# A four-layer graph network on one core: the third layer's sum by relation (25 quads dense, digits in pairs, eight groups ahead) and the marks of the last hop in two places

## The chip, the core and the metric

The kernel runs on one core of a Trainium2 chip. Its engines work side by side and meet only at semaphores: TensorE (PE, with its weight loads as PEld), VectorE (DVE), ScalarE (ACT), GpSimd (POOL) and SyncE (SP, which here only issues DMAs). The metric is the device time of one execution, in microseconds (us).

## What is computed

Four graph layers over 3125 nodes of 128 features and 100000 edges, each with a residual and a layer norm around it:

```
x = norm(x + L0(x))   # three hops: H = spmm(H), weights 1/sqrt(deg) at both ends
x = norm(x + L1(x))   # four-head attention, at most 8 neighbours per row and head
x = norm(x + L2(x))   # sum over edges of weight * x[src] @ W_neigh, + x @ W_self + b
x = norm(x + L3(x))   # 8 relations:
    h   = einsum('nd,rdo->rno', x, W_rel); agg[dst] += h[edge_type, src]
    out = relu(x @ W_self.T + b + agg / max(deg, 1))
```

The edges come sorted by destination. They are cut into 261 groups of 384 (three chunks of 128). All edges of a group end in a window of 16 nodes that begins at the group's base.

## The kernel before

**Adjacency (`add_and_turn`).** A dense matrix of edge counts `adj` (25 tiles of 128 nodes by 3200) is built group by group: DVE makes one-hot tiles (L527, L529), PE multiplies them, ACT puts the counts into `adj`. For the first `DENSE_TYPED` groups the same loop also makes *codes*: DVE one more one-hot (L533), ACT two scaled ones (L613), PE three more matmuls (L594), ACT one more copy (L621), and SP stores the codes of each *quad* of four groups. A code holds, for one source node and one window place, the count of edges of each of the 8 relations, two bits each.

**Three hops (`propagate`).** Each hop makes 25 tiles, each from 25 matmuls into one of five `acc` buffers (L1001). DVE reduces a tile (L1058), scales it, and in the first two hops splits it into three bf16 parts. DVE also makes 25 *marks* for the attention, one tile of 128x3200 int16 each (`make_mark`, L1066 and L1068): one beside every fifth tile of hops one and two (10 in all), and one beside each of the first 15 tiles of the last hop. SP stores each mark to memory (L976). There is one `mark` buffer, so `make_mark` waits until the mark before it is stored (`marks_out`). In the last hop the second parts buffer `h1` is free, but for its first two thirds, which hold the rows `xin`.

**Sum by relation (`typed_sum`), the last stage but one.** Groups are summed in two ways, side by side:
- *Dense*: for 23 quads (92 groups). SP loads a quad's codes. For each of 8 relations DVE takes a two-bit digit (`take`, L1804, named `weighted<-weighted` in the trace since it works in scratch), and ACT casts it into `whole` (L1791). PE then runs 25 steps of three matmuls each (L1891) against the three parts of x, and DVE adds the four results to `by_type` (`add_quad`, L1820). Digits alternate between two buffers, and so do `whole` and `product`.
- *Gathered*: for the other 169 groups. POOL issues three indirect DMAs each (L1775) into a ring of six groups of rows, DVE makes three one-hots (`make`, L1811), PE sums (L1880) and DVE adds (L1820).

The order is written out by hand: `after` says behind which of the 575 PE steps each gathered group is summed, evenly. DVE's list for a quad has slots: in slot s it takes digit s of the next quad, then adds the quad's gathered group s and makes the one-hots three groups on; the adds of the quad before stand in slot 2. Ahead of all this DVE takes the 8 digits of quad 0 and splits all of x into parts in four instructions of 128x3200 (`split`, L803 to L806). PE starts only behind that split.

Of the kernel before, what the change touches and what calls it, by code (L numbers as in the profile page):

```python
# [23 lines left out]
ds = bass.ds  # L24

P = 128
# [17 lines left out]

QUADS, QUAD = 23, 4
DENSE_TYPED = QUADS * QUAD
MOST = 3
CODES = QUAD * KEYS  # L50
# [868 lines left out]
def propagate(g, adj, deg, in_deg, x, att, w, a, h1):  # L919
# [5 lines left out]
    UN, HOPS = 5, 3  # L925
    PIECES = TILES // PIECE
    PW = PARTS * D
    EARLY = (HOPS - 1) * (TILES // UN) * MARKS_BESIDE
    with g.phase() as ctx:
        h = [g.sbuf(ctx, "hop_parts", [P, TILES, PW], BF16), h1]  # L930
# [5 lines left out]
        val = g.sbuf(ctx, "val", [P, D], F32)  # L936
        rest = g.sbuf(ctx, "rest", [P, D], F32)
        unused = g.sbuf(ctx, "unused", [P, NP], U8)
        mark = g.sbuf(ctx, "mark", [P, TILES, P], I16)
        negated, marked, marks_out = (g.sem(ctx, n) for n in ("negated", "marked", "marks_out"))  # L940
        excess = g.sbuf(ctx, "excess", [P, TILES], F32)
        exceeded = g.sbuf(ctx, "exceeded", [P, 1], F32)
        under_most = g.sbuf(ctx, "under_most", [P, 1], F32)
# [16 lines left out]
        @block.sync  # L960
        def _(sp):
            for q in range(PIECES - 1):
                sp.dma_start(xin[:, q * PIECE:(q + 1) * PIECE, :],
                             x[q * PIECE * P:(q + 1) * PIECE * P, :].rearrange("(t p) d -> p t d", p=P))\
                  .then_inc(loaded[q], 16)

            sp.wait_ge(cleared, 1)
            last = (PIECES - 1) * PIECE
            sp.dma_start(xin[:, last:FULL, :], x[last * P:FULL * P, :].rearrange("(t p) d -> p t d", p=P))\
              .then_inc(loaded[PIECES - 1], 16)  # L970
            sp.dma_start(xin[0:REST, FULL, :], x[FULL * P:NODES, :]).then_inc(loaded[PIECES - 1], 16)
            sp.dma_start(att.w[:, :], w).then_inc(w_loaded, 16)

            def store_marks(q):
                sp.wait_ge(marked, q + 1)
                sp.dma_start(g.marks[q * P:(q + 1) * P, :].rearrange("p (k c) -> p k c", c=P),  # L976
                             mark[:, :, :].bitcast(BF16)).then_inc(marks_out, 16)

            for q in range(EARLY):
                store_marks(q)  # L980
            sp.wait_ge(cleared, 2)
            load_rows(sp, x, xin, again)
            for q in range(EARLY, TILES):
                store_marks(q)
            sp.wait_ge(w_loaded, 16)
            sp.wait_ge(marks_out, 16 * TILES + 16)

        @block.tensor
        def _(pe):
# [43 lines left out]
        def _(dve):  # L1033
            step = Steps(dve, vec)
            dve.sem_inc(drained, UN)
            dve.sem_inc(marks_out, 16)
            nc.vector.memset(h[1][:, :, :].rearrange("p t d -> p (t d)").bitcast(U32)[:, FULL * D:TILES * D], 0)\
              .then_inc(cleared, 1)
            norm.start(step)
# [20 lines left out]
                ins.then_inc(drained, 1)  # L1060
                dve.wait_ge(drained, n + UN + 1)

            def make_mark(q, counts):

                dve.wait_ge(marks_out, q * 16 + 16)
                nc.vector.tensor_scalar(mark[:, :, :], counts, float(TOPK), -1.0, ALU.min, ALU.mult).then_inc(negated, 1)  # L1066
                dve.wait_ge(negated, q + 1)
                nc.vector.tensor_scalar(mark[:, :, :], mark[:, :, :], MARK, None, ALU.bitwise_and).then_inc(marked, 1)  # L1068

            for hop in range(HOPS - 1):  # L1070
                with dve.Fori(0, TILES // UN) as i:
                    step.enter(i, 4 * UN)
                    for b in range(UN):
                        t = i * UN + b
                        total(hop, i, b)
                        step(nc.vector.tensor_scalar(val[:, :], val[:, :], s2[:, ds(t, 1)], None, ALU.mult))
                        split(step, nc, lambda j: h[1 - hop % 2][:, ds(t, 1), j * D:(j + 1) * D], val[:, :],
                              rest[:, :]).then_inc(parts_ready, 1)
                        dve.wait_ge(parts_ready, t + hop * TILES + PIECES + 1)
                        if b < MARKS_BESIDE:  # L1080
                            q = i * MARKS_BESIDE + (hop * (TILES // UN) * MARKS_BESIDE + b)
                            make_mark(q, adj[:, :, ds(q * P, P)])
                    step.leave(TILES // UN)

            nc.vector.memset(h[1][:, :, :].rearrange("p t d -> p (t d)").bitcast(U32)[:, FULL * D:TILES * D], 0)\
# [3 lines left out]
            for t in range(TILES):  # L1089
                total(HOPS - 1, t // UN, t % UN)  # L1090
                if t == 0:
                    dve.wait_ge(again, 32)
                step(nc.vector.scalar_tensor_tensor(xin[:, t, :], val[:, :], s1[:, t:t + 1], xin[:, t, :],
                                                    ALU.mult, ALU.add))
                norm.take(t, xin[:, t, :])
                if EARLY + t < TILES:
                    make_mark(EARLY + t, adj[:, :, (EARLY + t) * P:(EARLY + t + 1) * P])
            norm.finish(dve, step, xin, res_ready)
            dve.wait_ge(res_ready, TILES)
            dve.wait_ge(over_summed, 2)  # L1100
# [624 lines left out]
def typed_sum(g, cols, x, acc, scratch):  # L1725
# [2 lines left out]

    nc = g.nc
    RING, UN, SLOTS = 6, 3, 2  # L1730
    width = TYPES * WIN
    gathers = list(range(DENSE_TYPED, GROUPS))
    N = len(gathers)
    STEPS = QUADS * TILES

    after = {}
    for k in range(N):
        after.setdefault(min(-(-(k + 1) * STEPS // N), STEPS) - 1, []).append(k)
    in_quad = [[k for st in range(q * TILES, (q + 1) * TILES) for k in after.get(st, [])] for q in range(QUADS)]
    with g.phase(gpsimd_transfers=True) as ctx:  # L1740
        whole = g.sbuf(ctx, "whole", [P, SLOTS, TILES, QUAD, TYPES, WIN], BF16)
# [7 lines left out]
            "p (t d) -> p t d", d=D)  # L1749
        product = [g.psum(ctx, "product", [P, 512], F32) for _ in range(2)]  # L1750
        sums = [g.psum(ctx, "sums", [P, 512], F32) for _ in range(UN)]
        x_loaded, x_split, vec = (g.sem(ctx, n) for n in ("x_loaded", "x_split", "vec"))
        taken, cast, multiplied = (g.sem(ctx, n) for n in ("taken", "cast", "multiplied"))
        code_in = [g.sem(ctx, "code_in") for _ in range(2)]
        hot_made, summed, added, tick = (g.sem(ctx, n) for n in ("hot_made", "summed", "added", "tick"))
# [3 lines left out]
        @block.sync  # L1759
        def _(sp):  # L1760
            sp.dma_start(code[0], g.codes[0:P, :]).then_inc(code_in[0], 16)
            sp.dma_start(rows_x, x.rearrange("(t p) d -> p t d", p=P)).then_inc(x_loaded, 16)
            for q in range(1, QUADS):
                if q >= 2:
                    sp.wait_ge(taken, (q - 1) * TYPES)
                sp.dma_start(code[q % 2], g.codes[q * P:(q + 1) * P, :]).then_inc(code_in[q % 2], 16)
# [14 lines left out]
        @block.scalar  # L1781
        def _(act):
            nc.scalar.preload_act_table(ACT.Copy)
            for q in range(QUADS):
                for r in range(TYPES):
                    if r == 0 and q == 1:
                        act.wait_ge(x_split, 1)
                    if r == 0 and q >= 2:
                        act.wait_ge(multiplied, q - 1)
                    act.wait_ge(taken, q * TYPES + r + 1)  # L1790
                    nc.scalar.copy(whole[:, q % 2, :, :, r, :].rearrange("p t g w -> p (t g) w"),  # L1791
                                   digit[r % 2].rearrange("p (a w) -> p a w", w=WIN)).then_inc(cast, 1)

        @block.vector
        def _(dve):
# [36 lines left out]
                    add(q * QUAD + j, product[q % 2][:, j * width:(j + 1) * width])  # L1832

            step = Steps(dve, vec)
            make(0)
            for r in range(TYPES):
                take(0, r)
                if r < UN - 1:
                    make(r + 1)
            dve.wait_ge(x_loaded, 16)  # L1840
            split(step, nc, lambda j: x_part[:, :, j, :], rows_x, rows_x).then_inc(x_split, 1)
            for q in range(QUADS):
                mine = in_quad[q]
                for s in range(max(len(mine), TYPES)):
                    if s == 2 and q >= 1:
                        add_quad(q - 1)
                    if s < TYPES and q + 1 < QUADS:
                        if s == 0 and q == 0:
                            dve.wait_ge(x_split, 1)
                        take(q + 1, s)  # L1850
                    if s < len(mine):
                        add_gathered(mine[s])
                        if mine[s] + UN < N:
                            make(mine[s] + UN)
# [5 lines left out]
        @block.tensor  # L1860
        def _(pe):

            count = 0
            for q in range(QUADS):
                mine = in_quad[q]
                for s in range(max(len(mine), TYPES)):
# [14 lines left out]
                                           start=(c == 0), stop=(c == CHUNKS - 1))  # L1881
                ins.then_inc(summed, 1)

            pe.wait_ge(x_split, 1)
            for q in range(QUADS):
                pe.wait_ge(cast, (q + 1) * TYPES)
                if q >= 2:
                    pe.wait_ge(added, added_by["quad", q - 2])
                for t in range(TILES):
                    for j in range(PARTS):  # L1890
                        ins = nc.tensor.matmul(product[q % 2][:, :], x_part[:, t, j, :],  # L1891
                                               whole[:, q % 2, t, :, :, :].rearrange("p g r w -> p (g r w)"),
                                               start=(t == 0 and j == 0), stop=(t == TILES - 1 and j == PARTS - 1))
                    if t == TILES - 1:
                        ins.then_inc(multiplied, 1)
                    for k in after.get(q * TILES + t, []):
                        sum_rows(k)
# [500 lines left out]
```

## Time and profile before

| | |
|---|---|
| Time, median of three runs | 3475.79 us (3471.16 to 3482.37) |
| The profiled execution | 3474.21 us, span 3472.5 us |
| PE busy in the span | 2264.7 us (65%) |
| DVE / ACT / POOL busy | 2076.8 / 1685.3 / 1767.7 us |
| Mean granted TensorE clock | 0.854 of full |
| `add_and_turn`'s loop | about 68 to 435 us |
| Last hop | 694 to 815 us |
| `typed_sum` | 2694 to 3373 us |

The profiled execution took 1.6 us less than the median. No engine is busy throughout; the kernel is a chain of stages, and each has to be read by itself.

### The profile page before, as it was taken

The page shows a single profiled execution, that of the slowest core. Times are in us where ns is not written, and L with a number is a line of the kernel's source. Part 1 is how long each engine was busy: PE and PEld are TensorE (multiplying, and loading weights), DVE is VectorE, ACT ScalarE, POOL GpSimd, SP SyncE. Part 2 cuts the span into 40 slices and gives each one's busy share as a digit, 9 for nine tenths or more (in the row PEclk, how much of TensorE's full clock was granted, in tenths as well). Part 3 has the DMA queues.
Part 4 walks back from the last instruction along what each step waited for, and adds up shares of the span by engine and source line. Part 5 has one row for each costly group of instructions (what it writes and reads, how often), then busy time and mean ns, then how long its engine had stood idle before and what let it go on. Part 6 is the DMA issues. An engine that isn't in the chain of part 4 may idle for free. (4 is left out here: it accounts for less than half of the span.)

```text
span 3472.5 us, 55511 instructions
## 1 busy us (share of the span) xinstructions
PE 2264.7 (65%) x14928; PEld 1395.4 (40%) x14929; DVE 2076.8 (60%) x6820; ACT 1685.3 (49%) x2872; POOL 1767.7 (51%) x1828
## 2 busy tenths in 40 slices
PE   3988869986665364166044001899997588787768
PEld 1444445553243232033033001677776354444437
DVE  7999955556756566175387316788863544444423
ACT  4965579000387486278100002888874444444411
POOL 2000000000477777777777772677760777777750
PEclk9999979998999698598555555999996799999988
DMA  1100010032144233134142112111111222222211
GB/s 39 73 30 2 2 39 38 38 132 96 54 127 137 60 118 118 32 108 122 28 132 79 21 17 69 47 51 52 52 48 40 86 65 65 66 64 65 65 54 32
DMA packets 109225, 222.23 MB, mean 64 GB/s; under 512 B 32357, under 2 KB 69486, under 8 KB 109014
## 3 DMA queue, kind: packets, MB, share of 16 engines
q1 hardware_dynamic: 52374, 148.14, 12.2%
q0 software_dynamic: 56256, 71.55, 8.5%
q8 instruction: 99, 1.62, 0.2%
q14 instruction: 112, 0.92, 0.1%
q10 hardware_dynamic: 384, 0.00, 0.0%
HBM read 182.21 MB, written 37.35 MB: 63 GB/s over the span
## 5 line engine op out<-in xcount | busy, mean ns | idle before, releaser
L1338 POOL DMA_INDIRECT rows<-ranked_rows,where x800 | 770.4, 963 | 250.5 <-issue 239.9
L1775 POOL DMA_INDIRECT rows<-x,source x507 | 513.6, 1013 | 255.2 <-issue 248.2
L1424 DVE MAX8 found_in<-keys 128x8 f32<-128x768 f32 (+1 forms) x400 | 372.3, 986 | 329.1 <-PE keys L1560 321.8
L1560 PE MATMUL keys<-diagonal,marks 128*128 128x128 bf16 x2500 | 231.9, 247 | 396.2 <-POOL diagonal L1313 234.8
L1891 PE MATMUL product<-whole,x_part 128*128 128x512 bf16 x1725 | 415.8, 388 | 84.7 <-DVE x_part L806 43.5
L1791 ACT CAST whole<-weighted 128x1600 bf16<-128x1600 uint16 x184 | 276.6, 1524 | 370.0 <-DVE weighted L1804 370.0
L2008 POOL DMA_INDIRECT rows<-x,spot x351 | 334.2, 952 | 158.5 <-issue 102.5
L1560 PEld LDWEIGHTS keys<-diagonal,marks 128*128 128x128 bf16 x2500 | 174.4, 110 | 455.7 <-POOL diagonal L1313 236.1
L1001 PE MATMUL acc<-hop_parts,adj 128*128 128x384 bf16 x1875 | 315.7, 332 | 42.2 <-DVE hop_parts L806 25.8
L1891 PEld LDWEIGHTS product<-whole,x_part 128*128 128x128 bf16 x1725 | 170.7, 100 | 262.7 <-ACT whole L1791 48.9
L1584 ACT ACTIVATE below<-score,their_scores 128x1664 bf16<-128x1664 f32 (+1 forms) x150 | 242.9, 1620 | 58.9 <-PE rank L1548 58.8
L1962 ACT ACTIVATE hot_low<-hot_plain,weight_part 128x128 bf16<-128x128 bf16 x864 | 265.1, 391 | 12.8 <-DVE hot_plain L2055 12.3
L1820 DVE TENSOR_TENSOR by_type<-by_type,sums 128x128 f32 x169 | 48.8, 289 | 355.7 <-PE sums L1880 340.1
L2127 PE MATMUL count<-hot_key,hot_low 128*128 128x400 bf16 x1296 | 247.9, 337 | 20.2 <-ACT hot_low L1962 12.9
L1001 PEld LDWEIGHTS acc<-hop_parts,adj 128*128 x1875 | 185.8, 99 | 171.8 <-issue 55.5
L527 DVE TENSOR_SCALAR hot_key<-keys_row,key 128x400 bf16<-128x400 int16 x783 | 249.7, 319 | 4.2 <-PEq L119 1.4
L1587 ACT ACTIVATE squares<-below 128x1664 bf16<-128x1664 bf16 (+1 forms) x150 | 230.4, 1536 | 4.7
L1536 PE MATMUL rank<-below,minus_half 128*128 128x512 bf16 (+1 forms) x525 | 201.2, 386 | 38.8 <-ACT squares L1587 38.6
L581 PE MATMUL count<-hot_key,hot_low 128*128 128x400 bf16 x783 | 175.2, 332 | 47.8 <-DVE hot_low L529 20.3
L1880 PE MATMUL sums<-hot,rows 128*128 128x128 f32 x1014 | 153.1, 289 | 76.3 <-DMA rows<-x,source 73.8
L1298 POOL MEMSET later<- 128x128 bf16 x1 | 0.2, 204 | 393.0 <-POOLq L119 393.0
L958 POOL MEMSET a_diag<- 128x8 f32 x1 | 0.1, 104 | 392.9 <-POOLq L119 392.9
(299 smaller groups left out, 4580.6 us busy)
## 6 DMA issues: line engine op xcount, KB each, us to landing
marks<-edge_marks SPq DMA_DIRECT2D x100, 800.0 KB, 4.4
edge_marks<-mark SPq DMA_DIRECT2D x25, 800.0 KB, 3.2
rows<-ranked_rows,where POOLq DMA_INDIRECT x800
type_codes<-code SPq DMA_DIRECT2D x23, 400.0 KB, 2.4
weighted<-type_codes SPq DMA_DIRECT2D x23, 400.0 KB, 3.1
rows<-x,source POOLq DMA_INDIRECT x507, 2.5
rows<-x,spot POOLq DMA_INDIRECT x351
score<-neighbour_scores SPq DMA_DIRECT2D x4, 832.0 KB, 5.3
```

Source lines behind the costliest of these rows:

```text
L527: nc.vector.tensor_scalar(hot_key[:, b, c, :], g.keys_row[:, 0:KEYS], key[:, n, c:c + 1], None, ALU.is_equal)
L1001: ins = nc.tensor.matmul(acc[b][:, :], adj[:, k, ds((i * UN + b) * P, P)], h[hop % 2][:, k, :], start=(k == 0), stop=(k == TILES - 1))
L1338: pool.indirect_dma_start(rows[:, h % 2, t, k, :], None, att.ranked[h], bass.IndirectOffsetOnAxis(ap=where[:, h, t, k:k + 1], axis=0))\
L1424: nc.vector.max(found_in[:, n % 2, p * TOPK:(p + 1) * TOPK], keys[p % 2][:, 0:(b - a) * P])\
L1560: ins = nc.tensor.matmul(keys[p % 2][:, (c - a) * P:(c - a + 1) * P], marks[:, n % RING, c, :], diagonal[:, h % 2, c, :].bitcast(BF16), st ...
L1584: nc.scalar.activation(below[:, m % 2, 0:n], score[:, lo * P:hi * P], ACT.Sign, scale=-1.0, bias=att.theirs[:, t, h:h + 1]).then_inc(signe ...
L1775: pool.indirect_dma_start(rows[:, k % RING, c, :], None, x, bass.IndirectOffsetOnAxis(ap=cols["source"][:, n, c:c + 1], axis=0))\
L1791: nc.scalar.copy(whole[:, q % 2, :, :, r, :].rearrange("p t g w -> p (t g) w"), digit[r % 2].rearrange("p (a w) -> p a w", w=WIN)).then_in ...
L1891: ins = nc.tensor.matmul(product[q % 2][:, :], x_part[:, t, j, :], whole[:, q % 2, t, :, :, :].rearrange("p g r w -> p (g r w)"), start=(t ...
L1962: ins = nc.scalar.activation(hot_low[:, j % PLACES, c, part, :], hot_plain[:, j % PLACES, c, :], ACT.Copy, scale=weight_part[:, part, ds(i ...
L2008: pool.indirect_dma_start(rows[:, j, c, :], None, x, bass.IndirectOffsetOnAxis(ap=spot[:, j, c:c + 1], axis=0))\
L2127: ins = nc.tensor.matmul(count[j % 2][:, :], hot_low[:, j % PLACES, c, part, :], hot_key[:, j % PLACES, c, :], start=(c == 0 and part == 0 ...
```

## The change

1. `QUADS` goes from 23 to 25: 100 groups are dense and 161 gathered.
2. In `typed_sum` eight gathered groups stand in front of the first quad (`FIRST`); the other 153 are spread over 625 PE steps.
3. Two digits are taken in each of the slots 0 to 3, in place of one in each of the slots 0 to 7.
4. x is loaded in five pieces and split piece by piece between the first digits; PE waits for each piece on its own.
5. In the last hop the marks alternate between the `mark` buffer and the unused third of `h1`, each with its own semaphore.

```diff
-QUADS, QUAD = 23, 4
+QUADS, QUAD = 25, 4
...
+    slot = lambda q: max(q - EARLY, 0) % 2
...
+        mark = [g.sbuf(ctx, "mark", [P, TILES, P], I16)[:, :, :],
+                h1[:, :, :].rearrange("p t d -> p (t d)")[:, 2 * TILES * D:3 * TILES * D].bitcast(I16)
+                .rearrange("p (k c) -> p k c", c=P)]
...
-                dve.wait_ge(marks_out, q * 16 + 16)
+            def make_mark(q, counts, place, stored):
+                dve.wait_ge(marks_out[place], stored)
...
+    FIRST = 8
...
-    for k in range(N):
-        after.setdefault(min(-(-(k + 1) * STEPS // N), STEPS) - 1, []).append(k)
+    for k in range(FIRST, N):
+        after.setdefault(min(-(-(k + 1 - FIRST) * STEPS // (N - FIRST)), STEPS) - 1, []).append(k)
...
-            sp.dma_start(rows_x, x.rearrange("(t p) d -> p t d", p=P)).then_inc(x_loaded, 16)
+            load_pieces(sp, x, rows_x, x_loaded)
...
-            make(0)
+            for k in range(UN):
+                make(k)
             for r in range(TYPES):
                 take(0, r)
-                if r < UN - 1:
-                    make(r + 1)
-            dve.wait_ge(x_loaded, 16)
-            split(step, nc, lambda j: x_part[:, :, j, :], rows_x, rows_x).then_inc(x_split, 1)
+                if r < TILES // PIECE:
+                    a, b = r * PIECE, (r + 1) * PIECE
+                    dve.wait_ge(x_loaded[r], 16)
+                    split(step, nc, lambda j: x_part[:, a:b, j, :], rows_x[:, a:b, :], rows_x[:, a:b, :])\
+                        .then_inc(x_split, 1)
+            for k in range(FIRST):
+                add_gathered(k)
+                make(k + UN)
...
-                    if s < TYPES and q + 1 < QUADS:
+                    if 2 * s < TYPES and q + 1 < QUADS:
...
-                        take(q + 1, s)
+                        take(q + 1, 2 * s)
+                        take(q + 1, 2 * s + 1)
...
-            pe.wait_ge(x_split, 1)
+            for k in range(FIRST):
+                sum_rows(k)
...
+                    if q == 0 and t % PIECE == 0:
+                        pe.wait_ge(x_split, t // PIECE + 1)
```

DVE at the start of `typed_sum`, before (`weighted<-weighted` are the digits, `hot<-keys_row,typed` the one-hots of `make`):

```order
L1811 TENSOR_SCALAR hot<-keys_row,typed 128x128 x3
L1804 TENSOR_SCALAR weighted<-weighted 128x1600
L1811 TENSOR_SCALAR hot<-keys_row,typed 128x128 x3
L1804 TENSOR_SCALAR weighted<-weighted 128x1600
L1811 TENSOR_SCALAR hot<-keys_row,typed 128x128 x3
L1804 TENSOR_SCALAR weighted<-weighted 128x1600 x6
L803 CAST x_part<-whole 128x25x128
L804 TENSOR_TENSOR whole<-whole,x_part 128x3200
L805 CAST x_part<-whole 128x25x128
L806 TENSOR_TENSOR x_part<-whole,x_part 128x25x128
```

The same place in the changed kernel (its lines are numbered anew: digits are L1817 and one-hots L1824); the five rows of digit and piece come five times in all, and three digits follow:

```order
L1824 TENSOR_SCALAR hot<-keys_row,typed 128x128 x9
L1817 TENSOR_SCALAR weighted<-weighted 128x1600
L803 CAST x_part<-whole 128x5x128
L804 TENSOR_TENSOR whole<-whole,x_part 128x640
L805 CAST x_part<-whole 128x5x128
L806 TENSOR_TENSOR x_part<-whole,x_part 128x5x128
```

All three one-hot sets now stand ahead of the digits, and the split is in five parts between them.

DVE in the middle of a quad, before:

```order
L1804 TENSOR_SCALAR weighted<-weighted 128x1600
L1817 TENSOR_LOAD base_row
L1817 ISA x2
L1820 ISA
L1820 TENSOR_TENSOR by_type<-by_type,sums 128x8x16
L1811 TENSOR_SCALAR hot<-keys_row,typed 128x128 x3
```

and in the changed kernel:

```order
L1817 TENSOR_SCALAR weighted<-weighted 128x1600 x2
L1830 TENSOR_LOAD base_row
L1830 ISA x2
L1833 ISA
L1833 TENSOR_TENSOR by_type<-by_type,sums 128x8x16
L1824 TENSOR_SCALAR hot<-keys_row,typed 128x128 x3
```

Two digits now stand where one stood, in slots 0 to 3; the later slots hold none.

PE at the start of the stage, before:

```order
L1891 MATMUL product<-whole,x_part 128x512 x12
L1880 MATMUL sums<-hot,rows 128x128 x3
L1891 MATMUL product<-whole,x_part 128x512 x9
L1880 MATMUL sums<-hot,rows 128x128 x3
L1891 MATMUL product<-whole,x_part 128x512 x12
```

and in the changed kernel (sums are L1902, products L1916):

```order
L1902 MATMUL sums<-hot,rows 128x128 x24
L1916 MATMUL product<-whole,x_part 128x512 x15
L1902 MATMUL sums<-hot,rows 128x128 x3
L1916 MATMUL product<-whole,x_part 128x512 x12
L1902 MATMUL sums<-hot,rows 128x128 x3
```

Eight groups are summed before the first product, and then 12 (at times 15) product matmuls stand between two sums, where 9 or 12 stood.

## Rows read from the trace of the kernel before

**Rows 1.** A window: us, busy us of PE, PEld, DVE, ACT, POOL, then clock, DMA.

```profile
2900.00:3000.00 100.00, 79.05 (x405) 43.97 (x406) 39.66 (x140) 41.46 (x29) 77.10 (x76) 0.97 0.23 67
```

**Rows 2.** POOL's gathers, L1775: durations; what POOL waited for (us, times).

```profile
L1775 POOL DMA_INDIRECT rows<-x,source x507: 940/945/4244, 2694.4 to 3364.6; - x169
...
  PE sums L1880: 6.7, 11
...
L1775 POOL DMA_INDIRECT rows<-x,source x507 | 513.6, 1013 | 255.2 <-issue 248.2 <-PE sums L1880 6.7 <-DMA rows<-x,source 0.3
```

**Rows 3.** Timeline of the stage's start: start us, us, engine, line.

```profile
2694.38 0.95 POOL L1775 DMA_INDIRECT rows<-x,source  x1 [97.66 <-issue]
...
2711.14 4.12 POOL L1775 DMA_INDIRECT rows<-x,source  x1 [0.30 <-issue]
...
2718.07 4.24 POOL L1775 DMA_INDIRECT rows<-x,source  x1 [0.30 <-issue]
...
2727.20 0.94 POOL L1775 DMA_INDIRECT rows<-x,source  x1 [3.64 <-PE sums L1880]
```

**Rows 4.** Timeline, steady part, single digits beside gathers.

```profile
3298.85 0.95 POOL L1775 DMA_INDIRECT rows<-x,source  x1 [0.30 <-issue]
...
3299.84 0.57 DVE L1804 TENSOR_SCALAR weighted<-weighted 128x1600 uint16<-128x1600 uint16 x1
3300.10 1.12 POOL L1775 DMA_INDIRECT rows<-x,source  x1 [0.30 <-issue]
...
3304.02 1.30 POOL L1775 DMA_INDIRECT rows<-x,source  x1 [0.30 <-issue]
```

**Rows 5.** Timeline, two digits together: the first and the costliest of 14 places.

```profile
2744.93 1.06 DVE L1804 TENSOR_SCALAR weighted<-weighted 128x1600 uint16<-128x1600 uint16 x2
2745.32 0.99 POOL L1775 DMA_INDIRECT rows<-x,source  x1 [0.30 <-issue]
...
2933.83 1.05 DVE L1804 TENSOR_SCALAR weighted<-weighted 128x1600 uint16<-128x1600 uint16 x2
2933.87 1.83 POOL L1775 DMA_INDIRECT rows<-x,source  x1 [0.30 <-issue]
```

**Rows 6.** Timeline of PE, early in the stage: products and sums.

```profile
2756.60 0.83 PE L1880 MATMUL sums<-hot,rows 128*128 128x128 f32 x6
2757.27 2.11 PE L1891 MATMUL product<-whole,x_part 128*128 128x512 bf16 x9
2759.21 0.83 PE L1880 MATMUL sums<-hot,rows 128*128 128x128 f32 x6
```

**Rows 7.** Waits in the stage: engine, waited for, us in total, times, longest.

```profile
PE sums L1880 <- DMA rows<-x,source: 73.8, 92, 2.1
...
PE product L1891 <- ACT whole L1791: 41.1, 16, 3.2
```

**Rows 8.** Timeline of PE: the middle hop, and the last hop.

```profile
587.91 103.31 PE L1001 MATMUL acc<-hop_parts,adj 128*128 128x384 bf16 x625 [2.86 <-DVE hop_parts L806]
694.09 50.32 PE L1001 MATMUL acc<-hop_parts,adj 128*128 128x384 bf16 x300 [2.87 <-DVE hop_parts L806]
...
794.72 20.48 PE L1001 MATMUL acc<-hop_parts,adj 128*128 128x384 bf16 x125 [1.89 <-DVE val L1058]
```

**Rows 9.** Timeline of DVE in the last hop, one tile with a mark.

```profile
751.00 0.55 DVE L1058 TENSOR_REDUCE val<-acc 128x128 f32<-128x384 f32 x1
...
754.39 1.82 DVE L1066 TENSOR_SCALAR mark<-adj 128x3200 int16<-128x3200 bf16 x1 [2.12 <-DMA edge_marks<-mark]
...
757.15 0.55 DVE L1058 TENSOR_REDUCE val<-acc 128x128 f32<-128x384 f32 x1
```

**Rows 10.** The page's DMA issues: KB each, median us from issue to landing.

```profile
edge_marks<-mark SPq DMA_DIRECT2D x25, 800.0 KB, 3.2
```

**Rows 11.** Adjacency loop by window: with codes, then without.

```profile
68.00:208.00 140.00, 130.77 (x759) 62.85 (x757) 135.74 (x659) 134.88 (x379) 0.00 (x0) 0.99 0.18 70
208.00:435.00 227.00, 186.93 (x1619) 95.70 (x1618) 218.60 (x1054) 118.45 (x223) 0.00 (x0) 1.00 0.01 4
```

More of the change, by code:

```diff
@@ L938, in propagate @@
         unused = g.sbuf(ctx, "unused", [P, NP], U8)
-        mark = g.sbuf(ctx, "mark", [P, TILES, P], I16)
-        negated, marked, marks_out = (g.sem(ctx, n) for n in ("negated", "marked", "marks_out"))
+        mark = [g.sbuf(ctx, "mark", [P, TILES, P], I16)[:, :, :],
+                h1[:, :, :].rearrange("p t d -> p (t d)")[:, 2 * TILES * D:3 * TILES * D].bitcast(I16)
+                .rearrange("p (k c) -> p k c", c=P)]
+        negated, marked = g.sem(ctx, "negated"), g.sem(ctx, "marked")
+        marks_out = [g.sem(ctx, "marks_out") for _ in mark]
         excess = g.sbuf(ctx, "excess", [P, TILES], F32)
@@ L972, in _ @@
             sp.dma_start(att.w[:, :], w).then_inc(w_loaded, 16)
+            sp.wait_ge(w_loaded, 16)
             def store_marks(q):
@@ L976, in store_marks @@
                 sp.dma_start(g.marks[q * P:(q + 1) * P, :].rearrange("p (k c) -> p k c", c=P),
-                             mark[:, :, :].bitcast(BF16)).then_inc(marks_out, 16)
+                             mark[slot(q)].bitcast(BF16)).then_inc(marks_out[slot(q)], 16)
             for q in range(EARLY):
@@ L984, in _ @@
                 store_marks(q)
-            sp.wait_ge(w_loaded, 16)
-            sp.wait_ge(marks_out, 16 * TILES + 16)
+            for k in range(2):
+                sp.wait_ge(marks_out[k], 16 * sum(slot(q) == k for q in range(TILES)) + 16)
         @block.tensor
@@ L1035, in _ @@
             dve.sem_inc(drained, UN)
-            dve.sem_inc(marks_out, 16)
+            dve.sem_inc(marks_out[0], 16)
+            dve.sem_inc(marks_out[1], 16)
             nc.vector.memset(h[1][:, :, :].rearrange("p t d -> p (t d)").bitcast(U32)[:, FULL * D:TILES * D], 0)\
@@ L1061, in total @@
                 dve.wait_ge(drained, n + UN + 1)
-            def make_mark(q, counts):
-                dve.wait_ge(marks_out, q * 16 + 16)
-                nc.vector.tensor_scalar(mark[:, :, :], counts, float(TOPK), -1.0, ALU.min, ALU.mult).then_inc(negated, 1)
+            def make_mark(q, counts, place, stored):
+                dve.wait_ge(marks_out[place], stored)
+                nc.vector.tensor_scalar(mark[place], counts, float(TOPK), -1.0, ALU.min, ALU.mult).then_inc(negated, 1)
                 dve.wait_ge(negated, q + 1)
-                nc.vector.tensor_scalar(mark[:, :, :], mark[:, :, :], MARK, None, ALU.bitwise_and).then_inc(marked, 1)
+                nc.vector.tensor_scalar(mark[place], mark[place], MARK, None, ALU.bitwise_and).then_inc(marked, 1)
             for hop in range(HOPS - 1):
@@ L1081, in _ @@
                             q = i * MARKS_BESIDE + (hop * (TILES // UN) * MARKS_BESIDE + b)
-                            make_mark(q, adj[:, :, ds(q * P, P)])
+                            make_mark(q, adj[:, :, ds(q * P, P)], 0, q * 16 + 16)
                     step.leave(TILES // UN)
@@ L1095, in _ @@
                 norm.take(t, xin[:, t, :])
-                if EARLY + t < TILES:
-                    make_mark(EARLY + t, adj[:, :, (EARLY + t) * P:(EARLY + t + 1) * P])
+                q = EARLY + t
+                if q < TILES:
+                    make_mark(q, adj[:, :, q * P:(q + 1) * P], slot(q),
+                              16 + 16 * sum(slot(r) == slot(q) for r in range(q)))
             norm.finish(dve, step, xin, res_ready)
@@ L1751, in typed_sum @@
         sums = [g.psum(ctx, "sums", [P, 512], F32) for _ in range(UN)]
-        x_loaded, x_split, vec = (g.sem(ctx, n) for n in ("x_loaded", "x_split", "vec"))
+        x_loaded = [g.sem(ctx, "x_loaded") for _ in range(TILES // PIECE)]
+        x_split, vec = g.sem(ctx, "x_split"), g.sem(ctx, "vec")
         taken, cast, multiplied = (g.sem(ctx, n) for n in ("taken", "cast", "multiplied"))
@@ L1786, in _ @@
                     if r == 0 and q == 1:
-                        act.wait_ge(x_split, 1)
+                        act.wait_ge(x_split, TILES // PIECE)
                     if r == 0 and q >= 2:
@@ L1846, in _ @@
                         add_quad(q - 1)
-                    if s < TYPES and q + 1 < QUADS:
+                    if 2 * s < TYPES and q + 1 < QUADS:
                         if s == 0 and q == 0:
-                            dve.wait_ge(x_split, 1)
-                        take(q + 1, s)
+                            dve.wait_ge(x_split, TILES // PIECE)
+                        take(q + 1, 2 * s)
+                        take(q + 1, 2 * s + 1)
                     if s < len(mine):
@@ L1861, in _ @@
         def _(pe):
-            count = 0
+            count = FIRST
+            for k in range(FIRST):
+                added_by["gathered", k] = k + 1
             for q in range(QUADS):
@@ L1882, in sum_rows @@
                 ins.then_inc(summed, 1)
-            pe.wait_ge(x_split, 1)
+            for k in range(FIRST):
+                sum_rows(k)
             for q in range(QUADS):
```

## The prediction

> **What bounds the kernel now.** I read first the page's busy table, where no engine passes 65%, so each changed stage has to be judged alone. Three stages are touched.
>
> The sum by relation I read by windows. In a steady window [rows 1] PE is busy 79%, DVE 40%, ACT 41%, POOL 77%. That alone would name PE. The waits of POOL's own line say otherwise [rows 2]: 507 gathers from 2694.4 to 3364.6 us, and in all that time POOL waited for PE only 6.7 us. The rest of its idle time is "issue": 248.2 us, of which 97.66 us lie before the first gather [rows 3], and 0.30 us stand before each later one. So POOL sends gathers back to back: one starts 1.25 us after the other (3298.85, 3300.10) [rows 4]. PE in turn waited 92 times for gathered rows, 73.8 us in all [rows 7]. POOL's count of gathers times its pace is the stage. I check that: 507 x 1.249 = 633.2 us; the median gather is 0.945 us and the mean 1.013 [rows 2], so 507 x 0.068 = 34.5 us are stretches; 3.4 us are true waits for PE (6.7 less 11 x 0.30, the most of it the 3.64 at 2727.20 [rows 3]). The sum is 671.1 us. Measured: 3364.6 + 1.25 - 2694.4 = 671.5 us.
>
> Where do the stretches come from? Two gathers took 4.12 and 4.24 us [rows 3]; they lie under the split's second and fourth instructions, the two that read two tiles (6.5 us of stretch). The other 28 us lie almost wholly on gathers that a digit of DVE overlaps: 1.12 us with the digit of 3299.84, 0.95 where there is none [rows 4].
>
> In the last hop, the row of the middle hop shows that PE does 25 tiles in 103.31 us when nothing holds it [rows 8]. The last hop goes from 694.09 to 794.72 + 20.48 = 815.20 us: 121.11 us for the same 625 matmuls. DVE holds it: from one reduce to the next it takes 757.15 - 751.00 = 6.15 us, of which 2.12 us are a wait for the store of the last mark [rows 9].
>
> In the adjacency loop DVE is busy 97% with codes and 96% without [rows 11]: DVE bounds it.
>
> **The change, part by part.**
>
> *Marks in two places.* The 2.12 us wait goes, since a store of 3.2 us [rows 10] now has a whole tile more. DVE then needs 6.15 - 2.12 = 4.03 us per tile with a mark, PE 103.31 / 25 = 4.13. PE is the slower, with five `acc` buffers between. DVE begins a few microseconds late, behind the reload of x, which these buffers hold. So the hop takes PE's 103.31 us: 694.09 + 103.31 = 797.40, against 815.20. **-17.8 us.** Next in line is PE itself. If DVE kept a part of its wait, at 4.5 us a tile say, its 15 marked tiles would last 67.5 us and PE's 62.0; those 5.5 us lie within the buffers and the ten tiles without a mark. So it stays near -17.8, and I allow -16.
>
> *25 quads.* POOL issues 161 x 3 = 483 gathers, 24 fewer. 483 x 1.249 = 603.3 us. PE gets 50 more steps. By the rows, sum to sum with 9 products between is 2759.21 - 2756.60 = 2.61 us, and of that 9 x 0.213 = 1.92 are products [rows 6]: 0.69 us per group and 0.64 per step. Now 625 steps lie between 153 groups, so 4.085 x 0.64 + 0.69 = 3.30 us per group, against POOL's about 4.0. PE keeps 17% in hand and stays hidden.
>
> *Adjacency.* Eight more groups have codes. A group costs 140 / 92 = 1.52 us with and 227 / 169 = 1.34 us without [rows 11], though the later ones also turn more tiles. I take 0.2 us each: **+1.6 us**. Bounds: 0, and 6 us if all that ACT adds there lay bare: (134.88 / 92 - 118.45 / 169) x 8 = 6.1.
>
> *Eight groups in front, and x in pieces.* PE used to start behind the whole split, and POOL ran out of ring there: the 3.64 us wait at 2727.20 [rows 3]. Now PE sums the first groups as soon as rows are there, and that wait goes: -3.4 us. The products start later, when the eighth group has landed (24 x 1.25 us of gathers and the 6.5 of stretch behind 2694.4, then landing and sum, about 2733), but from there PE gains 0.7 us on POOL with every group, so nothing follows. The split's two-input instructions have the same elements, so I leave their 6.5 us of stretch; bounds 0 and 7 (all of ten instructions of 0.7 us).
>
> *Two digits together.* It removes PE's waits for `whole` at quad starts (41.1 us in 16 waits [rows 7]), since all eight digits are done after slot 3. These waits are off the path, as POOL never stopped for them, so: 0. What counts is how much a pair stretches a gather. The trace has 14 pairs, where slot 7 had no group. The stretches that I read beside them (a gather's duration less 0.945) go from nothing over 0.05 (the first) to 0.89 us [rows 5]; they sum to 5.5 us, 0.394 each. Single digits: 147 of them with 22.7 us, 0.154 each. By singles 96 pairs would cost 29.6 us, by the pairs 37.8. Those eight pairs that began 0.95 to 1.2 us behind a gather's start, as in steady flow they do, average 0.51: 48.6 us. I take the mean of all pairs, 37.8, and 1.2 for the eight digits in front; before it was 28.
>
> The unlike prices have a likely reason: a gather waits while a digit runs, and a pair runs twice as long. The Trainium skill says so in stronger form (SBUF — State Buffer, "SBUF: two separate sides"): a VectorE operation in a mode with both ports keeps GpSimd from writing descriptors until it ends. By this rule alone each pair could hold a gather for its full 1.05 us, and 96 pairs would be 100 us; the pairs in this trace cost at most 0.89 and in the first place 0.05 [rows 5], so the trace agrees only in part; the rival from rows is the fourth below.
>
> *The stage.* 603.3 + 6.5 + 1.2 + 37.8 = 648.8 against 671.5: **-22.7 us.** Behind the last gather the tail is the same (last sum, five adds). Five more semaphores to clear: some 0.3 us.
>
> **Sum.** -17.8 - 22.7 + 1.6 + 0.3 = -38.6 us against the profiled 3474.2: 3435.6. The median of the runs is 1.6 us higher; I say 3436.
>
> **The rivals.**
> 1. *Pairs cost no more than single digits, or less:* 29.6 us or below, for when the flow settles, each stretch moves the next pair to another place in POOL's cycle, which the 1.12 and 1.30 us of neighbours show [rows 4]. Time 3436 - 8 = 3428, down to 3422 if the smaller split instructions hide too.
> 2. *PE becomes the bound.* Its 3.30 us per group hold at the granted 0.97 [rows 1]. At a mean of 0.8 they would be 4.13: 153 x 4.13 = 632 us from 2733, end at 3365, no gain in the stage: about 3458. For it: fewer pauses, more load. Against: PE waited in more than half of the groups.
> 3. *The wait for the mark's store goes into another:* DVE or SP holds the hop anyway, and -17.8 is lost: 3454. Against it: 3.2 us per store [rows 10] is less than one tile's 4.13, and there are two places.
> 4. *Slower:* each pair holds a gather nearly in full, 0.9 us, as in the costliest place [rows 5], since slots after `make` always begin at the same place in POOL's cycle. Stage: 603.3 + 6.5 + 1.2 + 86.4 = 697.4, +25.9; in all +10: 3484. From 0.8 us per pair on it eats all the gains. Against it: 9 of 14 pairs were under 0.5. The section of the Trainium skill named above speaks for this rival.
>
> **How the numbers follow.** Forecast 0.60 (own range 3430 to 3447, from the pair prices 0.33 and 0.51), rival 1 0.20, rival 2 0.07, rival 3 0.05, rival 4 0.04, something not named 0.04. The range 3424 to 3456 leaves out rivals 2 and 4 and the ends of 1, under 0.2. This measurement tells 0.3%, 10 us, from nothing: faster 0.93, same 0.03, slower 0.04.
>
> **What would show it.** The last hop's matmuls end 103 us after they start, and the wait for `edge_marks` is gone. The gathers last about 649 us, with no wait for PE above 1 us, and a mean of about 1.04 us each; PE's waits for `whole` are near zero. The adjacency loop is under 4 us longer. Wrong: a mean gather above 1.12 us, POOL waiting for PE, or a low granted clock in the stage.

## The result, and the profile after

The changed kernel takes **3419.27 us** (median of three, 3416.57 to 3424.92) against 3475.79: a ratio of 0.9838, with a 95% interval of 0.9806 to 0.9871. It is 56.5 us faster, where 39.8 (3436) had been forecast with a range down to 3424. Run again beside another set of runs of the kernel before, where some 56 us less were expected, it took 3422.52 against 3473.63, 51.1 us less (0.9861, interval 0.9844 to 0.9877). The direction and the places of the gain were right, its size was not: the time lies below the range.

The profiled execution is the slowest of the three (span 3423.2 us, against 3472.5 before). The last hop in it, PE's timeline (columns as in [rows 8]):

```profile
589.90 103.05 PE L1008 MATMUL acc<-hop_parts,adj 128*128 128x384 bf16 x625 [2.86 <-DVE hop_parts L806]
695.82 104.68 PE L1008 MATMUL acc<-hop_parts,adj 128*128 128x384 bf16 x625 [2.87 <-DVE hop_parts L806]
```

The hop starts 1.7 us later than in [rows 8], and its 625 matmuls stand in one row: no stall is left. It ends at 800.50 where it ended at 815.20. DVE's timeline shows how: the two lines of the second mark now write `hop_parts`, and nothing waits for a store.

```profile
707.34 0.99 DVE L1076 TENSOR_SCALAR mark<-mark 128x3200 int16<-128x3200 int16 x1
708.25 0.55 DVE L1066 TENSOR_REDUCE val<-acc 128x128 f32<-128x384 f32 x1
...
709.43 1.80 DVE L1074 TENSOR_SCALAR hop_parts<-adj 128x3200 int16<-128x3200 bf16 x1
711.27 0.99 DVE L1076 TENSOR_SCALAR hop_parts<-hop_parts 128x3200 int16<-128x3200 int16 x1
712.18 0.55 DVE L1066 TENSOR_REDUCE val<-acc 128x128 f32<-128x384 f32 x1
```

From reduce to reduce it is 712.18 - 708.25 = 3.93 us, for 6.15 in [rows 9].

The gathers of the sum by relation, which answer to [rows 2]: their line in the view by line, and who POOL waited for.

```profile
L1788 POOL DMA_INDIRECT rows<-x,source x483: 943/947/1871, 2690.4 to 3317.2; - x161
...
  PE sums L1902: 1.8, 6
...
L1788 POOL DMA_INDIRECT rows<-x,source x483 | 480.8, 995 | 244.8 <-issue 242.7
```

There are 24 fewer, POOL still waits for nothing (1.8 us in 627), the longest is 1.87 us where two had been over 4, and the mean is 0.995 us against 1.013. From first to last it is 626.8 us against 670.2. The page's row of products (which lacks some records of the 1875) says that PE's waits for casts are gone too:

```profile
L1916 PE MATMUL product<-whole,x_part 128*128 128x512 bf16 x1819 | 425.5, 381 | 2.4 <-issue 0.2
```

So the profiled spans differ by 49.3 us: 14.7 by the end of the hop, 43.4 in the gathers, 1.9 in what follows them, and 10.7 are lost on stretches that the change doesn't touch (from the hop's end to the first gather 1889.9 us against 1879.2). The profiles of the twelve other runs, all with the same code there, have that stretch at 1879 to 1885 us, the changed kernel's second one at 1882; so I put these 10.7 us down to the scatter of one execution.

### The profile page after: what moved, and what is told of

It reads as the page before. It is cut to its first block and busy times, and to the rows that moved or that the text cites. A ratio compares the mean times of both kernels' runs of the same rounds, so it can differ in the third digit from the quotient of the medians.

```text
span 3423.2 us, 55714 instructions
## 1 busy us (share of the span) xinstructions
PE 2275.0 (66%) x14943; PEld 1404.7 (41%) x15055; DVE 2093.9 (61%) x6836; ACT 1710.4 (50%) x2912; POOL 1737.7 (51%) x1804
## 5 line engine op out<-in xcount | busy, mean ns | idle before, releaser
L1788 POOL DMA_INDIRECT rows<-x,source x483 | 480.8, 995 | 244.8 <-issue 242.7
L1804 ACT CAST whole<-weighted 128x1600 bf16<-128x1600 uint16 x200 | 293.1, 1522 | 305.7 <-DVE weighted L1817 305.4
L1916 PE MATMUL product<-whole,x_part 128*128 128x512 bf16 x1819 | 425.5, 381 | 2.4 <-issue 0.2
L1916 PEld LDWEIGHTS product<-whole,x_part 128*128 128x128 bf16 x1875 | 184.9, 99 | 189.9 <-issue 5.1
L1008 PEld LDWEIGHTS acc<-hop_parts,adj 128*128 x1875 | 186.1, 99 | 154.2 <-issue 36.4
L1902 PE MATMUL sums<-hot,rows 128*128 128x128 f32 x966 | 147.0, 291 | 102.8 <-DMA rows<-x,source 86.6
L581 PE MATMUL count<-hot_key,hot_low 128*128 128x400 bf16 x783 | 177.1, 335 | 45.6 <-DVE hot_low L529 17.8
L1546 PE MATMUL rank<-below,minus_half 128*128 128x512 bf16 (+1 forms) x489 | 185.6, 383 | 29.7 <-ACT squares L1597 28.9
L529 DVE TENSOR_SCALAR hot_low<-keys_row,low 128x128 bf16<-128x128 int16 x783 | 195.0, 249 | 0.0
```

The source lines that it names most:

```text
L1008: ins = nc.tensor.matmul(acc[b][:, :], adj[:, k, ds((i * UN + b) * P, P)], h[hop % 2][:, k, :], start=(k == 0), stop=(k == TILES - 1))
L1788: pool.indirect_dma_start(rows[:, k % RING, c, :], None, x, bass.IndirectOffsetOnAxis(ap=cols["source"][:, n, c:c + 1], axis=0))\
```

## The experiments

Each is a short edit of one of the two kernels; the edits shown are cut to their main lines. Where a ratio stands, it is to the kernel before, run on the same chip.

**Marks alone.** The kernel before with `propagate` of the changed kernel.

```diff
-                dve.wait_ge(marks_out, q * 16 + 16)
+                dve.wait_ge(marks_out[place], stored)
```

> The kernel before with the changed last hop alone (marks in two places). If the hop was held by the wait for the store of the one mark, its matmuls last about 104 us where they lasted 121, and the time falls by 16 to 17 us. The rival, that the later stages (attention) give a part of it back, as the changed kernel's trace hints (15 us ahead at 840 us, 7 us ahead at 2110 us), expects 8 to 10 us instead.

Measured: 3457.50 against 3475.30 us, ratio 0.9949 (0.9933 to 0.9966): 17.8 us less. The hop's matmuls take what the free middle hop takes, by PE's timeline:

```profile
587.95 103.19 PE L1008 MATMUL acc<-hop_parts,adj 128*128 128x384 bf16 x625 [2.86 <-DVE hop_parts L806]
694.01 103.07 PE L1008 MATMUL acc<-hop_parts,adj 128*128 128x384 bf16 x625 [2.87 <-DVE hop_parts L806]
```

The hop's matmuls end 18.1 us earlier than before (797.08 against 815.20). That the medians differ by the forecast 17.8 us to the tenth is luck, as their interval goes from 12 to 23 us; but it leaves out the 8 to 10 us of the rival.

**25 quads alone.**

```diff
-QUADS, QUAD = 23, 4
+QUADS, QUAD = 25, 4
```

> The kernel before with 25 quads alone. If the number of gathers times their pace is the stage, 24 gathers fewer at 1.32 us give 32 us less there, and 1.7 us come back in the adjacency loop: 30 us less in all, with digits and split as before. The rival, that PE's waits at the start of a quad now reach the path, since PE has 3.6 us per group of work in place of 2.9, expects 10 to 20 us less and POOL waiting for PE.

Measured: 3479.53 against 3475.30 us, ratio 1.0014 (1.0002 to 1.0026). **The expectation failed, and with it the idea that the count of gathers alone makes the gain.** 24 gathers fewer gave nothing. The waits (who waited for whom, us, times, longest):

```profile
PE product L1891 <- ACT whole L1791: 87.6, 24, 4.6
...
POOL rows L1775 <- PE sums L1880: 49.7, 50, 4.2
```

PE's waits for casts at the quad starts doubled against [rows 7], and now they reach POOL: it waits 49.7 us for PE. The rival was right in kind and too small in size.

**The changed kernel with one digit per slot.**

```diff
-                    if 2 * s < TYPES and q + 1 < QUADS:
+                    if s < TYPES and q + 1 < QUADS:
...
-                        take(q + 1, 2 * s)
-                        take(q + 1, 2 * s + 1)
+                        take(q + 1, s)
```

> The changed kernel with one digit in each of the slots 0 to 7, as before. If what a digit costs depends on where in POOL's cycle it begins and on how many times DVE comes at all, 192 single digits stretch gathers by 0.16 us each, 31 us, in place of some 23: 8 to 10 us slower than the changed kernel. If a pair costs more than two single digits, as the prediction had it, it is 6 to 8 us faster. PE's waits for casts at quad starts come back, some 2 us each, and if they reach the path it is slower still.

Measured: 3478.32 against 3475.30 us, ratio 1.0010 (1.0000 to 1.0020), so some 54 to 59 us slower than the changed kernel. Neither main expectation held (8 to 10 us slower, or 6 to 8 faster); the last sentence names what happened, without its size. PE's timeline at a quad start:

```profile
2901.00 0.83 PE L1901 MATMUL sums<-hot,rows 128*128 128x128 f32 x6
2901.67 2.10 PE L1915 MATMUL product<-whole,x_part 128*128 128x512 bf16 x9
2907.01 1.46 PE L1915 MATMUL product<-whole,x_part 128*128 128x512 bf16 x3 [3.23 <-ACT whole L1804]
2908.26 1.49 PE L1901 MATMUL sums<-hot,rows 128*128 128x128 f32 x6
2909.54 3.14 PE L1915 MATMUL product<-whole,x_part 128*128 128x512 bf16 x12
2912.52 0.83 PE L1901 MATMUL sums<-hot,rows 128*128 128x128 f32 x6
```

PE waits 3.23 us for the last cast of the quad. Behind that wait the clock is at its lower level (granted 0.50 from 2907 to 2909 us): the next sum takes 1.49 us in place of 0.83, and the products up to it about twice theirs. From 2911 us on it is 1.00 again. Between 2800 and 3200 us PE has 15 such waits, of 3.2 to 5.2 us, and the mean granted clock there is 0.90. It is 0.91 with 25 quads alone, against 0.97 before and 0.99 in the changed kernel:

```profile
2800.00:3200.00 400.00, 339.86 (x1687) 191.66 (x1686) 161.32 (x548) 180.09 (x121) 277.40 (x282) 0.90 0.24 63
```

```profile
2800.00:3200.00 400.00, 356.08 (x1841) 195.88 (x1877) 185.23 (x614) 197.19 (x135) 306.48 (x307) 0.99 0.25 69
```

(One digit per slot first, the changed kernel second; columns as in [rows 1].) And POOL, at 66.2 us of waits for PE, is no longer the bound. The single digits themselves stretch gathers by only 17.6 us here; it is the waits that make the kernel slow. Why the wait grows with the quads can be read in DVE's list: a quad has eight slots for digits but now only 6.1 gathered groups (7.3 before), and the digits of slots 6 and 7 come behind the last group, as late as they can.

**Pairs alone.** The kernel before with the edit above reversed.

> The kernel before with two digits together in the slots 0 to 3, and nothing else. POOL bounds the stage there and waits for PE only 3 us, so the vanished waits of PE gain nothing by themselves. By the price of the prediction, 0.39 us a pair, it would be 88 x 0.39 = 34 in place of 28 us of stretch, 6 us slower. By the price in the changed kernel, 0.18, it is 16 us: 10 us faster. Either way within 0.3%; the stretch in the profile tells (mean gather 1.013 us before).

Measured: 3475.50 against 3473.63 us, ratio 1.0002 (0.9989 to 1.0016): nothing. PE has no wait for `whole` left, and with 23 quads nobody needed those waits gone. The gathers:

```profile
L1775 POOL DMA_INDIRECT rows<-x,source x507 | 510.1, 1006 | 255.4 <-issue 249.3
```

Mean 1.006 against 1.013 us: the stretch is 31.0 us (510.1 - 507 x 0.945), less than before by 3.5, and not more by 6, as the forecast's price had it.

**25 quads and pairs, nothing else.** Both edits on the kernel before.

> The kernel before with 25 quads and two digits together, but no gathered groups in front, x in one piece, and the old last hop. 25 quads alone gave nothing. If that was PE waiting for casts at quad starts and the lower granted clock behind those waits, pairs give the whole gain of the count back: about 32 to 36 us less than before. If instead PE simply has too much work with 25 quads, it stays near the time of before. What it lacks to the changed kernel, beside 17 us of the hop, is the split's two long stretches and the wait of POOL behind it, 6 to 10 us.

Measured: 3445.34 against 3473.63 us, ratio 0.9922 (0.9906 to 0.9939): 28.3 us less, from two edits that give nothing each (+4.2 and +1.9 us). POOL waits 7.1 us for PE, PE no longer for casts, and the granted clock between 2800 and 3200 us is 1.00. That settles it: the count sets how much there is to win, and the pairs let it be won. How much of the loss without pairs is PE's waits and how much the lower clock behind them, no run here parts. The gain lies under the expected 32 to 36 us (its interval goes from 21 to 33); the profile has 36.4 us of stretched gathers, 1.9 more than before. What is missing to the changed kernel beside the hop's 17.8 us is 5.0 us.

**The split in one piece.** The changed kernel, but with one `split` over all 25 tiles behind the digits of quad 0.

> The changed kernel with x split in four instructions of 128x3200 behind all eight digits. If the long instructions that read two tiles are what held two gathers for 3.2 us each, gathers of 4.1 to 4.2 us come back and the stage is 6 to 7 us longer; PE's sums of the first eight groups run ahead in any case, so no wait of POOL for PE is added. If it is the number of elements and not the length that counts, the pieces cost the same and nothing changes.

Measured: 3425.00 against 3475.30 us, ratio 0.9865 (0.9847 to 0.9882), which is 5.7 us above the first and 2.5 us above the second median of the changed kernel. The long gathers are back in the timeline:

```profile
2696.11 3.49 DVE L804 TENSOR_TENSOR whole<-whole,x_part 128x3200 f32<-128x3200 f32 x1
2696.85 3.57 POOL L1788 DMA_INDIRECT rows<-x,source  x1 [0.31 <-issue]
```

In the changed kernel the same instruction is 0.82 us long, and the gather beside it 0.95:

```profile
2695.41 0.95 POOL L1788 DMA_INDIRECT rows<-x,source  x1 [0.31 <-issue]
2695.48 0.82 DVE L804 TENSOR_TENSOR whole<-whole,x_part 128x640 f32<-128x640 f32 x1
```

The two long ones together are 3.57 + 3.09 - 2 x 0.945 = 4.8 us. The profile shows it plainly; the medians alone don't, as their intervals overlap those of the changed kernel.

**Narrow digits.** What do DVE's digits cost in all? From the second quad on, this kernel leaves out all but the first 16 columns of each digit.

```diff
+                n = CODES if q == 0 else WIN
-                nc.vector.tensor_scalar(digit[r % 2], code[q % 2], 2 * r, 3, ...
+                nc.vector.tensor_scalar(digit[r % 2][:, 0:n], code[q % 2][:, 0:n], 2 * r, 3, ...
```

> The changed kernel, but from the second quad on each digit takes only the first 16 of 1600 columns, and the rest of the digit tile keeps what the first quad left: that part of the result is left out, all casts, matmuls and adds stay. If DVE's digits are what stretches the gathers, the mean gather falls from 0.995 to 0.95 us, and the stage is 483 x 1.25 = 604 us from first to last gather, 23 us less. If the stretches have another source (PE's or the ring's), the gathers stay as they are.

Measured: 3397.19 against 3473.63 us, ratio 0.9787 (0.9770 to 0.9803), 25.3 us under the changed kernel on the same chip. The mean gather is 0.950 us, and first to last gather it is 604.8 us:

```profile
L1788 POOL DMA_INDIRECT rows<-x,source x483: 940/944/1411, 2678.7 to 3283.5; - x161
```

Its stretches are 483 x (0.950 - 0.945) = 2.4 us. With full digits they were 24.4 us (first profile) and 30.4 us (second). The digits are the source of nearly all of it. So engines do not meet only at semaphores, as the section on the chip has it: no semaphore stands between a digit of DVE and the gather that it lengthens.

**Codes in alternate rows.** The same digits, read from 5 rows of 320 and written to one of 1600.

```diff
-        code = [words[:, s * CODES:(s + 1) * CODES] for s in range(2)]
+        code = [words[:, 0:2 * CODES].rearrange("p (a s b) -> p a s b", a=5, s=2)[:, :, s, :] for s in range(2)]
...
-                nc.vector.tensor_scalar(digit[r % 2], code[q % 2], 2 * r, 3, ...
+                nc.vector.tensor_scalar(digit[r % 2].rearrange("p (a b) -> p a b", a=5), code[q % 2], 2 * r, 3, ...
```

> The changed kernel, but the codes of two quads stand in alternate rows of 320, so that a digit reads 5 rows of 320 and writes one of 1600. It computes the same. The Trainium skill (VectorE: DVE Perf Modes, on which modes the engine takes) lets the mode with both ports stand only where the outermost sizes are both even or equal; here they are 5 and 1600. If it is the second port that the digits and the gathers contend for, a digit becomes longer (1.5 times, 0.85 us) and stretches no gather: mean gather 0.95, the stage some 23 to 28 us shorter, DVE busy more but hidden. If any long DVE instruction does it, longer digits stretch the gathers more, and it is 10 us or more slower.

Measured: 3402.14 against 3478.90 us, ratio 0.9782 (0.9765 to 0.9800). A single digit takes 0.98 us (0.57 from flat rows). The timeline shows a pair of digits of 1.87 us, longer than any in the changed kernel, across two gathers of 0.94 us, with the next one unstretched too:

```profile
2999.59 0.94 POOL L1788 DMA_INDIRECT rows<-x,source  x1 [0.30 <-issue]
2999.88 1.87 DVE L1817 TENSOR_SCALAR weighted<-weighted 128x1600 uint16<-128x1600 uint16 x2
3000.84 0.94 POOL L1788 DMA_INDIRECT rows<-x,source  x1 [0.30 <-issue]
...
3002.09 0.94 POOL L1788 DMA_INDIRECT rows<-x,source  x1 [0.30 <-issue]
```

The gathers' mean is 0.952 us, and first to last 605.6 us, as with the narrow digits. So it isn't that DVE is busy, nor for how long, but in what form it reads its source. The Trainium skill (VectorE: DVE Perf Modes, section "What auto-detection actually checks") lets the modes with both ports stand only where the outermost sizes are both even or equal; here they are 5 and 1600. If the second port is what digits and gathers share, the effect follows. The runs show the effect and not the port, and they don't part the form of the rows from the slower pace that comes with it.

**More quads.** 27 quads; and 28 with `FIRST = 4`.

```diff
-QUADS, QUAD = 25, 4
+QUADS, QUAD = 27, 4
```

> The changed kernel with 27 quads. POOL then issues 459 gathers, 24 fewer: 31 us less at 1.30 us each. PE has 4.66 steps per group, 3.7 us at full clock against 3.9 for POOL. If POOL is still the bound, it is 28 us faster than the changed kernel (3 us go to the adjacency loop); if PE is, it is within 10 us of it, and POOL waits for PE.

> The changed kernel with 28 quads and four gathered groups in front in place of eight, which gives PE its products some 15 us earlier. POOL: 447 gathers, 47 us less; PE: 28 x 16 + 149 x 0.69 = 551 us of work at full clock, from about 2715. Both would end near 580 us behind the first gather. If they share so, it is 35 to 40 us faster than the changed kernel; if PE's waits and clock count, 20 or less.

Measured against 3478.90 us on the same chip: 3396.47 (0.9760, 0.9744 to 0.9776) and 3385.07 (0.9734, 0.9717 to 0.9750). They save 82.4 and 93.8 us, where the changed kernel saved 51.1 to 56.5: 26 to 31 and 37 to 43 us more, both as if POOL were the bound, which it is (2.7 and 6.1 us of waits for PE).

**Both.** 27 quads, four groups in front and the codes in alternate rows.

> 27 quads, four gathered groups in front and the codes in alternate rows of 320, together. If the two gains are of one queue (fewer gathers, and none of them stretched), the stage is 459 x 1.25 = 574 us, 50 us less than in the changed kernel, for 3 us more in the adjacency loop: about 3375 us. If PE takes over (27 x 16 + 153 x 0.69 = 538 us of work, from about 25 us behind the first gather), POOL waits for PE and it stays at 3385 us or above.

Measured: **3363.87** (3362.30 to 3371.04) against 3472.36 us, ratio 0.9682 (0.9664 to 0.9699): 108.5 us under the kernel before, and the fastest here. It is 11 us under the expected 3375, though the profiled execution, the slowest of four, is only 4 us under it.

```profile
L1788 POOL DMA_INDIRECT rows<-x,source x459: 940/944/1417, 2687.0 to 3263.1; - x153
...
  PE sums L1902: 7.6, 25
```

POOL takes 576.1 us. PE is busy 397 of the 400 us between 2800 and 3200 at full granted clock, so there both are near their ends.

## Why the prediction missed

*Marks in two places, right.* -17.8 us forecast; -17.8 alone, and a hop shorter by 16.4 us in the changed kernel's first profile, where its granted clock was 0.97 (0.99 with the marks alone), and by 18.1 us in the second.

*Adjacency, right.* +1.6 us forecast. With 25 quads alone the first hop starts 1.4 us later, in the changed kernel 2.5 and the last hop 1.7 us later.

*The count of gathers, right in its figure.* 483 x 1.249 us of bare gathers; the trace of the narrow digits gives 604.8 us first to last.

*The bound, right.* POOL waited for next to nothing, PE's waits at quad starts were gone.

**The step that failed is the price of stretched gathers:** "I take the mean of all pairs, 37.8, and 1.2 for the eight digits in front", and "the same elements, so I leave their 6.5 us". Together that is 45.5 us; the two profiles of the changed kernel have 24.4 and 30.4. The stage was 20.7 and 14.7 us shorter than the forecast 648.8.
- The pieces of the split and the eight digits in front, priced at 7.7 us together, cost 0.4 and 0.9. The forecast had named nothing as the lower bound of the split and taken the upper end. What a piece costs depends on where it begins: the fourth instruction of a piece mostly began 0.66 us before a gather and stretched it by under 0.05 us, but where it began 0.34 us before one, the gather took 1.31 us:

```profile
2688.67 0.82 DVE L806 TENSOR_TENSOR x_part<-whole,x_part 128x640 bf16<-128x640 f32 x1
2689.01 1.31 POOL L1788 DMA_INDIRECT rows<-x,source  x1 [0.30 <-issue]
```

- The 96 pairs, priced at 37.8 us, cost 23.1 and 29.3 us, 0.24 and 0.30 each and not 0.39. The 73 whose digits follow one another at once cost 13.3 and 18.5 us (0.18 and 0.25 each). In the other 23, one in nearly every quad, the second digit waits 0.85 us for ACT, which the forecast had not seen, and these cost 9.7 and 10.7 us (0.42 and 0.47 each). The 14 pairs of the kernel before stood at quad ends, and nine of them began 0.75 us or more behind a gather's start. Of the 73 in the changed kernel only 10 did in the first profile and 18 in the second. And a pair is not one long hold. The two rows of one quad:

```profile
2866.47 1.23 POOL L1788 DMA_INDIRECT rows<-x,source  x1 [0.30 <-issue]
2866.52 1.05 DVE L1817 TENSOR_SCALAR weighted<-weighted 128x1600 uint16<-128x1600 uint16 x2
...
2869.25 0.95 POOL L1788 DMA_INDIRECT rows<-x,source  x1 [0.30 <-issue]
...
2869.82 1.29 DVE L1817 TENSOR_SCALAR weighted<-weighted 128x1600 uint16<-128x1600 uint16 x2
```

In the first the gather waits (1.23 us) and the pair runs freely (1.05). In the second the gather is whole and the pair waits (1.29). Of the 73 pairs 44 took longer than 1.075 us in the first profile, and all of these together stretched gathers by 0.3 us; the other 29 cost 13.1 us, 0.45 each. In the second profile 32 were long, and the other 41 cost 18.5 us, again 0.45 each. In the kernel before only one of 14 was long, and the other 13 cost 0.42 each. So the price of a pair that runs freely was read rightly. What the forecast had wrong is that nearly every pair would run freely: 32 to 44 of the 73 waited themselves.

The Trainium skill (SBUF — State Buffer, "Who interferes with whom") says that whichever of the two issues first gets the shared ports for its whole instruction, and the other waits. The trace shows waiting in both directions, and I had used only one of them, DVE first. It does not show the rest: in the first row above the gather had begun 0.05 us before the pair and was still the one held, and by 0.29 us, not for the pair's 1.05.

A second step was incomplete, though it did not make the number wrong. "These waits are off the path, as POOL never stopped for them, so: 0" holds for 23 quads, as pairs alone show. But I costed the 25 quads as if they stood on their own, and they don't: without pairs the waits come onto the path, PE's clock falls behind most of them, and the gain is lost (+4.2 us in place of -28.3). An edit priced at nothing was the condition of the edit that paid. I had worked PE's room from rows at full clock (granted 1.00 from 2756 to 2760 us, not the 0.97 of rival 2) and without a stop at the quad's start; with single digits that room isn't there. What rival 2 describes, PE as the bound at a lower clock, is what 25 quads without pairs gave: 0.91 and 3479.5 us.

The rivals: the first came nearest. Its condition, all pairs for 29.6 us or less, holds in both profiles (23.1 and 29.3), and it had a chance of 0.20. A pair as such is no cheaper than two single digits, though: in the kernel with one digit per slot all digits together cost 17.6 us. Its times, 3428 down to 3422, were still above the first 3419 and meet the second 3422.5. The range was cut at 3424 though its own bounds, a split that costs nothing and pairs at the single digit's price, led to 3422.

The groups in front took POOL's wait away, as forecast: the true waits for PE are 4.7 us in the profile of 25 quads and pairs (7.1 less 8 x 0.30) and none in that of the whole split (2.4 us in 8). The medians agree (50.3 us less than before, against 17.8 + 28.3 = 46.1), but such a sum is uncertain by more than the 4 us. Between the first comparison's 56.5 us and the second's 51.1, whose intervals overlap, nothing here decides.

## What to carry to other kernels

A stage held by one queue is its count times its pace, but only while every other engine keeps its room; so work out the room at the place where that engine stops, at the clock that it has behind the stop, and price edits together. A price read beside 14 chance meetings is the price of their place in the cycle, so it moves when the order moves; count also the meetings in which the other side waits. Where DVE's work slows POOL's gathers, try the shape that DVE reads before moving the work.

## What the runs showed of the hardware

- A digit of 128x1600 uint16 takes 0.57 us from flat rows and 0.98 us from 5 rows of 320, and only the first stretches gathers: mean gather 0.995 to 1.008 us against 0.952. The kernel with the slower instruction saves 76.8 us, 20 to 26 more than the changed one.
- Beside a two-input DVE instruction of 3.49 us a gather of 0.945 us took up to 4.24 us. Cut into pieces of 0.82 us, it stretched a gather by 0.04 us when it began 0.66 us before it, and by 0.45 us (to 1.40) when it began 0.25 us before it, as in the kernel with codes in alternate rows.
- With waits of PE of 3.2 to 5.2 us at each quad start the mean granted clock from 2800 to 3200 us was 0.90, against 0.99 without them; the sum behind one took 1.49 us in place of 0.83.
